# The high half of Wo arrives by a casting DMA from GpSimd; ScalarE's four roundings a unit are removed

## The diff under test

The 32 roundings of ScalarE go. Eight DMAs, one a unit, issued by GpSimd, read the same raw Wo from memory a second time, cast it to float32r, and write `wo_hi`. The first is issued before the loop; the one for the unit u + 1 is issued at the head of GpSimd's loop for the unit u, after a wait, from the fifth load on, for `out_made` (the buffer it writes is free when the unit u - 3 has been multiplied). TensorE and GpSimd's subtractions wait for the DMA in place of ScalarE.

```diff
--- before.py
+++ after.py
@@ -159,7 +159,8 @@
         sum_bank = state_bank
 
         x_in, wq_in, wkv_in, wo_in = sems("x_in"), sems("wq_in", QBUF), sems("wkv_in"), sems("wo_in")
-        wo_hi_made, wo_lo_made = sem("wo_hi_made"), sem("wo_lo_made")
+        wo_hi_in = sems("wo_hi_in", OBUF)
+        wo_lo_made = sem("wo_lo_made")
         ident_in, tables_in, lora_in, mag_in, fw_in = (
             sem("ident_in"), sem("tables_in"), sem("lora_in"), sem("mag_in"), sems("fw_in", KT))
         lora_padded, squares_added, eps_set, mag_halved, x_kept, eff_scaled, out_copied = (
@@ -339,7 +340,7 @@
             def output(u, heads=range(GRP), part=0):
 
                 pe.wait_ge(o_ready, u + 1 + part)
-                pe.wait_ge(wo_hi_made, u * GRP + heads[-1] + 1)
+                pe.wait_ge(wo_hi_in[u % OBUF], 16 * (u // OBUF + 1))
                 pe.wait_ge(wo_lo_made, u * GRP + heads[-1] + 1)
                 for h in heads:
                     pe.matmul(out_bank[:, :], o_r[u % OBUF][:, h, :], wo_hi[u % OBUF][:, h, :],
@@ -490,12 +491,6 @@
                     act.activation(xT[:, half * KT // 2:(half + 1) * KT // 2, OWN, :],
                                    norm_bank[half][:, 0:HID // 2].rearrange("p (k t) -> p k t", k=KT // 2), ACT.Copy)\
                        .then_inc(xT_made[2], 1)
-
-            def split_wo(g, h):
-                act.wait_ge(wo_in[g % 2], 16 * (g // 2 + 1))
-                if g >= OBUF:
-                    act.wait_ge(out_made, g - OBUF + 1)
-                act.activation(wo_hi[g % OBUF][:, h, :], wo_raw[g % 2][:, h, :], ACT.Copy).then_inc(wo_hi_made, 1)
 
             def find_rstd(r, t):
 
@@ -621,12 +616,7 @@
                 if last:
                     copy_o(u - 1)
                 if not last:
-                    split_wo(u, 0)
-                if not last:
                     copy_kv(u + 1)
-                else:
-                    split_wo(u, 0)
-                split_wo(u, 1)
 
                 act.wait_ge(masked, u + 1)
                 for r in range(ROWS):
@@ -635,15 +625,11 @@
                 a.then_inc(e_made, 1)
                 if not last:
                     exp_k(u + 1)
-                else:
-                    split_wo(u, 2)
-                    split_wo(u, 3)
                 act.wait_ge(k2_turned, u + 1)
                 if u >= 1:
                     act.wait_ge(state_made, u)
                 act.activation(k2[:, :], k2_in, ACT.Copy).then_inc(k2_copied, 1)
                 if not last:
-                    split_wo(u, 2)
                     bend_gates(u + 1)
                 act.wait_ge(state_made, u + 1)
                 act.wait_ge(gates_made, u + 1)
@@ -938,8 +922,16 @@
                                    erec_k[i][:, :].unsqueeze(2).to_broadcast([P, HALVES, D]), ALU.mult)\
                     .then_inc(k_scaled, 1)
 
+            def load_wo_hi(g):
+                if g >= OBUF:
+                    pool.wait_ge(out_made, g - OBUF + 1)
+                pool.dma_start(wo_hi[g % OBUF][:, :, :], wo[g]).then_inc(wo_hi_in[g % OBUF], 16)
+
             def split_wo(g, h):
-                pool.wait_ge(wo_hi_made, g * GRP + h + 1)
+                pool.wait_ge(wo_hi_in[g % OBUF], 16 * (g // OBUF + 1))
+                pool.wait_ge(wo_in[g % 2], 16 * (g // 2 + 1))
+                if g >= OBUF:
+                    pool.wait_ge(out_made, g - OBUF + 1)
                 pool.tensor_tensor(wo_lo[g % OBUF][:, h, :], wo_raw[g % 2][:, h, :], wo_hi[g % OBUF][:, h, :].bitcast(F32),
                                    ALU.subtract).then_inc(wo_lo_made, 1)
 
@@ -953,12 +945,15 @@
             pool.wait_ge(mag_halved, 1)
             pool.wait_ge(inverted, 1)
             pool.tensor_tensor(colscale[:, :], inv_norm, half_mag, ALU.mult).then_inc(scale_made, 1)
+            load_wo_hi(0)
             rope_q(0)
             rope_k(0)
             scale_q(0)
             scale_k(0)
             for u in range(UNITS):
                 last = u == UNITS - 1
+                if not last:
+                    load_wo_hi(u + 1)
                 if u >= 1:
                     widen_o(u - 1)
                 split_wo(u, 0)
```

## What the kernel has to compute

```python
o_ = 0.5 * y + 0.5 * o_lin          # sliding-window attention and gated linear attention
o_ = o_.astype(jnp.bfloat16).astype(jnp.float32)
o = o_.transpose(0, 2, 1, 3).reshape(b, n, H * D) @ Wo      # H = 32, D = 128
x = x + attention(_layernorm(x))
```

## Where the time went without the edit

| What | before |
|---|---|
| time, median of 3 | 160.0 us (159.71 to 160.37) |
| profiled execution, its own time | 159.17 us |
| its span, slowest core | 157.4 us |
| TensorE busy | 148.8 us (95%) |
| ScalarE busy | 99.3 us (63%) |
| VectorE busy | 99.1 us (63%) |
| GpSimd busy | 80.6 us (51%) |
| roundings to `wo_hi`, ScalarE, 32 | 19.8 us, 625 ns each |
| subtractions to `wo_lo`, GpSimd, 32 | 43.2 us, 1359 ns each |
| bytes moved by DMA | 23.96 MB, mean 152 GB/s |
| chain that ended last | TensorE 87%, VectorE 5%, ScalarE 4%, issue 2%, GpSimd 1% |

### One profiled run, no edit

The page is one execution under the profiler, slowest core; times in us unless marked ns, Lnnn a source line. Parts: engine busy times, 40 slices in busy tenths (PEclk is TensorE's granted clock), DMA queues, the critical chain, the costliest instruction groups (busy, mean ns, idle before and its releaser), DMA issues.

```text
span 157.4 us, 2582 instructions; the slowest of 8 cores (156.1 to 157.4 us)
## 1 busy us (share of the span) xinstructions
PE 148.8 (95%) x718; PEld 109.3 (69%) x718; DVE 99.1 (63%) x321; ACT 99.3 (63%) x344; POOL 80.6 (51%) x82
## 2 busy tenths in 40 slices
PE   7999889599999999999999999999999999999992
PEld 7743437379558666965876887689678868687781
DVE  2567774431995597299549837962987699167541
ACT  3174221576869778976876887688678677972130
POOL 3013200353349943954895296559448952975100
PEclk9999999959999999999999999999999999999999
DMA  5999990299443758295475718363400610000001
GB/s 145 217 350 311 349 327 21 62 287 307 147 133 133 244 160 264 62 297 155 158 217 190 235 48 296 112 246 98 173 0 0 210 60 0 0 0 2 4 0 67
DMA packets 5102, 23.96 MB, mean 152 GB/s; under 512 B 576, under 2 KB 960, under 8 KB 3040
## 3 DMA queue, kind: packets, MB, share of 16 engines
q1 hardware_dynamic: 4752, 23.33, 46.6%
q10 hardware_dynamic: 336, 0.46, 1.1%
HBM read 23.53 MB, written 0.26 MB: 151 GB/s over the span
## 4 chain that ended last, share of the span: by engine, by line
PE 87%; DVE 5%; ACT 4%; issue 2%; POOL 1%; DVEq 0%; ACTq 0%; POOLq 0%
PE bank L324 19%; PE bank L309 15%; PE bank L420 5%; PE bank L259 5%; PE bank L390 5%; PE bank L345 4%; PE bank L453 4%; PE bank L449 4%; PE bank L347 4%; PE bank L273 4%; PE bank L372 2%; PE bank L475 2%; PE bank L284 2%; PE bank L397 2%; PE bank L441 1%
## 5 line engine op out<-in xcount | busy, mean ns | idle before, releaser
L943 POOL TENSOR_TENSOR wo_lo<-wo_raw,wo_hi 128x512 fp32r<-128x512 f32 x32 | 43.2, 1359 | 4.8 <-ACT wo_hi L498 4.6
L324 PE MATMUL bank<-wkv_raw,xT 128*128 128x256 f32 x128 | 31.7, 394 | 1.4 <-DVE rs_k L775 1.4
L309 PE MATMUL bank<-wq_raw,xT 128*128 128x512 f32 x64 | 30.2, 594 | 0.0
L324 PEld LDWEIGHTS bank<-wkv_raw,xT 128*128 128x128 f32 x128 | 24.5, 197 | 5.2 <-DVE rs_k L775 1.6
L921 POOL TENSOR_TENSOR rc_q<-rc_q,rs_q 128x512 f32<-128x512 f32 x8 | 10.2, 1270 | 30.0 <-DVE rs_q L757 30.0
L836 DVE CUSTOM_DVE_ANT_0 sc<-bank,cst 128x128 f32<-128x128 f32 x32 | 7.5, 288 | 21.2 <-PE bank L390 21.2
L498 ACT ACTIVATE wo_hi<-wo_raw 128x512 fp32r<-128x512 f32 x32 | 19.8, 625 | 0.0
L633 ACT ACTIVATE sc<-sc,scmin 128x128 f32<-128x128 f32 x32 | 12.5, 390 | 7.0 <-DVE scmin L836 7.0
L309 PEld LDWEIGHTS bank<-wq_raw,xT 128*128 128x128 f32 x64 | 10.9, 190 | 8.3 <-issue 7.6
L345 PE MATMUL bank<-wo_hi,o_r 128*128 128x512 f32 x32 | 15.5, 486 | 0.0
L926 POOL TENSOR_TENSOR rc_k<-rc_k,rs_k 128x256 f32<-128x256 f32 x8 | 5.8, 731 | 16.8 <-DVE rs_k L775 16.8
(11 more groups left out here) (121 smaller groups left out, 315.1 us busy)
## 6 DMA issues: line engine op xcount, KB each, us to landing
wq_raw<-wq_dram SPq DMA_DIRECT2D x8, 1024.0 KB, 5.5
wo_raw<-wo_dram SPq DMA_DIRECT2D x8, 1024.0 KB, 6.0
wkv_raw<-wkv_dram SPq DMA_DIRECT2D x8, 512.0 KB, 6.2
effT<-fwT_dram SPq DMA_DIRECT2D x4, 256.0 KB, 7.6
cst<-consts_dram SPq DMA_DIRECT2D x1, 512.0 KB, 12.5
x<-xs_dram SPq DMA_DIRECT2D x1, 256.0 KB, 3.3
x<-xs_dram ACTq DMA_DIRECT2D x1, 256.0 KB, 7.6
mT<-mag_dram SPq DMA_DIRECT2D x1, 256.0 KB, 8.2
```

The source lines that it names most:

```text
L309: mm = pe.matmul(q_bank[:, :], xT[:, k, OWN, :], wq_raw[u % QBUF][:, k, :], start=first, stop=last)
L324: mm = pe.matmul(kv_made_in[:, t, :, :], xT[:, k, t, :], wkv_raw[u % 2][:, k, :], start=k == 0, stop=k == KT - 1)
L943: pool.tensor_tensor(wo_lo[g % OBUF][:, h, :], wo_raw[g % 2][:, h, :], wo_hi[g % OBUF][:, h, :].bitcast(F32), ALU.subtract).then_inc(wo_lo ...
```

## Timing with the edit

New time over old: 1.149, so slower.

The kernel became slower: 184.12 us (median of 6 runs, 183.25 to 184.91) against 160.02 us (159.64 to 161.12) for the kernel before in the same runs, a ratio of 1.149 with a 95% interval of 1.145 to 1.153. That is 24.1 us more, where 16 us had been forecast. Single executions of the kernels that stall differ by whole stretches of lower clock on some cores, so for them the range or the clock of a core is given beside the median.

A forecast was written before the change was run, and what follows sets the result against it. The prediction took TensorE to bound the kernel where the change acts and summed 160.0 + 4 x (2.9 + 1.1) = 176.0 us, for stalls behind GpSimd's wait and its issue, with a range of 169.5 to 183.0 us.

The forecast's parts named there:

- ScalarE's relief: In the units, taking 19.8 us of roundings from ScalarE gives back at most about 1 us, TensorE's wait for its copy.
- the wait returns in four units: At the head of GpSimd's loops 3 to 6, waiting for `out_made` stalls TensorE; four times 2.9 + 1.1 us.
- GpSimd's work behind the wait: Widening, subtractions, `rope_k` and `rope_q` take 6.4 us after the output, so `rc_q` comes 2.9 us late for TensorE.
- allowance for its issue and semaphores: GpSimd's issue of a casting DMA, 0 to 2 us, and semaphores, a few tenths, counted as 1.1 us a loop.
- the second reading of Wo: 8 MB on top of 23.96 MB may delay the first units by a microsecond or two, pushing the time up.
- may cost clock: Stalls of TensorE might lower its clock and push the time up; no size was given.

## Looking back

### Why the prediction was right or wrong

**What caused the outcome.** GpSimd issues each casting DMA at the head of its loop and must first wait until the buffer's old contents have been multiplied. With four buffers and outputs three units late, that product stands near the end of TensorE's unit, while GpSimd's loop begins in its first half. The wait stops GpSimd for 9 to 11 us in four loops, the rotated k and q for the next unit come late, and TensorE, which bounds the kernel, stalls; its clock then falls as well. With a fifth buffer for the high half, and all the new traffic kept, the kernel took 159.46 us against 159.69 us before (ratio 0.9992, 0.9969 to 1.0015). With that wait alone put into the kernel before, it took 181.38 us in its fastest execution and 184.54 us as the median of seven (up to 187.86), against 184.12 us for the change.

**Right: ScalarE's relief is worth nothing at the end.** At most 1 us had been forecast. With the fifth buffer ScalarE was busy for 82.7 us in place of 99.3 us, and the time stayed the same; even the 1.0 us that TensorE waits for ScalarE's `state` remained.

**Right: the wait returns in four units, and its size.** The forecast was 4.0 us a unit, of which 2.9 us from GpSimd's work behind the wait and 1.1 us by allowance for its issue and semaphores, 16.0 us together. Measured from the end of the output to the turn of `rc_q`, three units lost 3.6 us each and the last 4.8 us, 15.7 us together. An issue took 0.60 us and the semaphore 0.3 us. The agreement is a little lucky in its parts: each of the three lost less than forecast, and the last one more. There no projection stands between the output and the turn of `rc_k`, so TensorE waited 2.96 us for `rc_k` in place of 1.25 us.

**Right: the second reading of Wo is harmless.** A microsecond or two at the start had been held possible. With the fifth buffer it cost nothing that can be seen.

**Wrong: the clock had no term in the sum.** The prediction said only that stalls "may cost clock" and pushed the time up by no number. That is the step that failed, and it put the time above the range of 169.5 to 183.0 us. After the stalls of the unit 5 the granted clock was 0.50, and eight projection products took 3.62 us where they take 1.89 us at the full clock. With TensorE kept busy by idle products during its stalls, GpSimd's wait untouched, the mean clock was 0.99 on all cores and the kernel took 179.05 us, against 190.37 us for the unaltered changed kernel, timed again on the same chip: 11.3 us of clock. Of these, some 6 us are long stretches at 0.81 of the clock, of open cause, which did not come in the executions behind the 184.12 us. In those, the dips to 0.50 cost about 5 us: on the slowest core the stretch from the output product of the unit 1 to that of the unit 2 took 21.14 us, against 18.50 us with the stalls filled, and the one from the output product of the unit 3 to the end 32.15 us, against 29.55 us. The Trainium skill, page "TensorE: Matmul & The Clock Gate", section "Why this matters for your kernels", warns that idle gaps between bursts of matmuls bring the lower clock back. These runs agree: mean clocks of 0.88 to 0.95 on the cores with the gaps, 0.99 and more with the gaps filled.

**Missed: work pushed together collides.** The 3.1 us that TensorE waited before the scores in two units were not foreseen. They came from VectorE `tensor_tensor` instructions with two SBUF inputs, held beside GpSimd's burst, one of them for 7.80 us in place of 0.75. With TensorE at the full clock throughout, the scores of those two units came 3.5 us late. Moving that work elsewhere removed the hold and left the time at 190.50 us against 190.37 us on the same chip, with about 0.9 us to be seen only between cores of equal clock. The reason is in the traces: where the clock falls in a unit, the projection before the scores takes 3.6 us in place of 1.9 us, and covers the hold. The two costs partly stand in the same place.

**The sum that the runs give.** Over the 160.0 us before come 15.7 us on the path that was forecast, 3.5 us before the scores and about 5 us of clock, 184.4 us, where 184.12 us was measured. The forecast had the first of these terms and neither of the others.

### What to carry to other kernels

When a load or a write moves to an engine that runs in program order, ask of each wait that goes with it where in the other engine's unit the event falls, and what the waiting engine still owes to the bounding one behind it; one more buffer (here 8 KB a partition) can be the whole difference between 184 and 159 us. When a change makes TensorE stall repeatedly, price the clock as well as the gaps. Compare such kernels side by side in one measurement, and core against core of a like clock. Relief for an engine beside the bounding one is worth at most the bounding engine's waits on it, and here not even those.

### What the runs showed of the hardware

- A VectorE `tensor_tensor` with two SBUF inputs was held not for one GpSimd instruction but for a run of them: it was issued at 92.41 us, six GpSimd instructions began and ended between 93.72 and 99.66 us while it was open, and it ended at 100.21 us, 0.5 us after the last. In the other direction, `es_k` on GpSimd took 1.10 us in place of 0.60 when VectorE got in before it (unit 5).
- The same kernel took 184.1 us in one measurement and 190.4 us in another, while the kernel before took 160.0 and 159.7 us beside it. Its cores with mean clocks of 0.94 or more had like spans in both (178.1 to 183.1 us, and 179.0 to 182.3 us); the others of the second, at mean clocks of 0.87 to 0.90, had spans of 184.9 to 188.7 us, and in the profiled execution long stretches at 0.81.
- Where the clock was 0.50, eight products of 128 x 256 took 3.62 us in place of 1.89 us. Products of `ones` with `ones` in the stalls kept the mean clock at 0.989 or more on all cores of four executions.
- A DMA of 1 MB that casts float32 to float32r cost GpSimd 0.60 to 0.75 us of issue, and landed in 9.5 us (median) beside the other loads.
